# A four-layer graph network: scattering expert results by node, an earlier first slot, and layer 2's norm and table rows on other engines

**Profile.** One profiled execution on the slowest core, in us unless ns is written; L12 is line 12 of the kernel. 1 busy time (PEld: TensorE's weight loads), 2 busy tenths in 40 slices (PEclk: granted clock), 3 DMA queues, 4 the chain that ended last, 5 costly groups with the idle time before them and its releaser, 6 DMA issues.

```text
span 1509.9 us, 18546 instructions
## 1 busy us (share of the span) xinstructions
PE 1372.5 (91%) x6325; PEld 1080.5 (72%) x6325; DVE 856.1 (57%) x1462; ACT 494.2 (33%) x839; POOL 417.1 (28%) x527
## 2 busy tenths in 40 slices
PE   6889999999999999879994997499999979999994
PEld 4658787888888888668883686366666657878883
DVE  7766524414514223333334758688989856996554
ACT  7870313222222222332221311045555433322220
POOL 1001000000130000023233413588888833432111
PEclk9999899999999999989997999799999999999997
DMA  3010101122221212454446201378777751100111
GB/s 114 1 71 29 70 29 64 56 84 77 91 84 50 91 49 101 151 188 129 124 124 235 93 22 56 126 246 256 248 246 249 231 173 35 43 21 23 48 49 35
DMA packets 61599, 159.02 MB, mean 105 GB/s; under 512 B 9616, under 2 KB 10128, under 8 KB 58832
## 3 DMA queue, kind: packets, MB, share of 16 engines
q1 hardware_dynamic: 43040, 99.47, 18.8%
q0 software_dynamic: 18480, 58.48, 12.8%
HBM read 120.41 MB, written 37.51 MB: 105 GB/s over the span
## 4 chain that ended last, share of the span: by engine, by line
PE 67%; DVE 10%; POOL 8%; DMA 8%; issue 4%; ACT 2%; SPq 0%; POOLq 0%; DVEq 0%; ACTq 0%
PE banks L2048 11%; PE banks L2024 10%; PE banks L2026 10%; PE banks L2025 10%; PE banks L2012 3%; PE banks L1976 3%; POOL gathered_more L828 3%; POOL gathered L828 3%; PE banks L2088 3%; PE banks L2089 3%; PE banks L2090 3%; DMA gathered<-x_table,src_index 2%; POOL edge_attr_split L819 2%; DMA gathered_more<-x_table,src_index 1%; PE banks L1887 1%
## 5 line engine op out<-in xcount | busy, mean ns | idle before, releaser
L2048 PE MATMUL banks<-h_split,adj_src_dst 128*128 128x512 f32 x800 | 184.6, 393 | 6.2 <-ACT agg_nodes L1017 6.2
L2048 PEld LDWEIGHTS banks<-h_split,adj_src_dst 128*128 128x128 f32 x800 | 151.9, 190 | 38.3 <-ACT agg_nodes L1017 6.7
L2024 PE MATMUL banks<-w_first,x_agg_split 128*128 128x512 f32 x400 | 156.9, 392 | 2.7 <-DVE x_agg_split L1627 1.7
L2025 PE MATMUL banks<-w_first,x_agg_split 128*128 128x512 f32 x400 | 155.8, 390 | 0.0
L2026 PE MATMUL banks<-w_first,x_agg_split 128*128 128x512 f32 x400 | 155.8, 389 | 0.0
L2024 PE MATMUL banks<-w_hi,split 128*128 128x512 f32 x320 | 132.4, 414 | 11.0 <-DVE split L1761 5.9
L2026 PE MATMUL banks<-w_hi,split 128*128 128x512 f32 x320 | 128.1, 400 | 0.0
L2025 PE MATMUL banks<-w_lo,split 128*128 128x512 f32 x320 | 127.9, 400 | 0.0
L1429 DVE TENSOR_TENSOR h_nodes<-banks,bias_first 128x512 f32<-128x512 f32 x40 | 27.7, 691 | 133.6 <-PE banks L2026 133.6
L776 POOL DMA_INDIRECT slot_gathered<-h_rows,slot_rows x23 | 23.1, 1003 | 277.5 <-PE banks L2070 141.4
L2191 PE MATMUL banks<-w_edge_split,edge_attr_split 128*128 128x512 f32 x157 | 80.5, 513 | 20.2 <-POOL edge_attr_split L819 20.1
(11 more groups left out here) (285 smaller groups left out, 3025.2 us busy)
## 6 DMA issues: line engine op xcount, KB each, us to landing
h_rows<-h_nodes SPq DMA_DIRECT2D x40, 256.0 KB, 2.0
agg_rows<-agg_nodes SPq DMA_DIRECT2D x40, 256.0 KB, 2.0
edge_attr_raw<-in_edge_attr_dram SPq DMA_DIRECT2D x40, 256.0 KB, 2.7
w_stage<-in_w_dram SPq DMA_DIRECT2D x9, 1024.0 KB, 5.0
w_routed_raw<-in_w_dram SPq DMA_DIRECT2D x8, 1024.0 KB, 7.0
w_raw<-in_w_dram SPq DMA_DIRECT2D x32, 256.0 KB, 3.8
slot_outputs<-slot_out SPq DMA_DIRECT2D x23, 256.0 KB, 3.6
x_for_residual<-x_spill SPq DMA_DIRECT2D x20, 256.0 KB, 2.6
```

The source lines that it names most:

```text
L2024: nc.tensor.matmul(out, xh[:, c], wh[:, k, :], start=start and k == 0, stop=False)
L2025: nc.tensor.matmul(out, xh[:, c], wl[:, k, :], start=False, stop=False)
L2048: last = nc.tensor.matmul(psum_bank[2 + m % 2], adj_src_dst[:, k, n * P:(n + 1) * P], h_split[:, half, k], start=k == 0 and half == 0, sto ...
```

**Old kernel.**

| | before |
|---|---|
| median of 3 runs | 1509.45 us (1503.99 to 1513.76) |
| profiled execution | 1511.84 us, span 1509.9 us |
| TensorE busy | 1372.5 us (91%) |
| VectorE busy | 856.1 us (57%) |
| ScalarE busy | 494.2 us (33%) |
| GpSimd busy | 417.1 us (28%) |
| chain that ended last | PE 67%, DVE 10%, POOL 8%, DMA 8%, issue 4%, ACT 2% |

**Computes.**

```python
def sage_conv(h, W_l, b_l, W_r):
    aggr = segment_sum(h[src], dst) * inv_deg
    return aggr @ W_l + b_l + h @ W_r
# layer 1: each expert e: h = relu(sage_conv(h, ...)) twice
sel = take_along_axis(expert_outputs, top_i)          # the two chosen experts
x = layernorm(x + sum(sel * top_v))
# layer 2
h = x @ W_self.T + mean_of_neighbours(x) @ W_neigh.T + bias
x = layernorm(x + layernorm(h) * gamma + beta)
# layer 3 starts with
msg = relu(x[src] + edge_attr @ W_edge + b_edge)
```

**Change tried.** A table entry for each slot row becomes a record of four words: the row to gather, the place of the result (node, plus 1280 for the second choice; a row of its own for empty entries) and the gate. ReLU takes the gate as its scale, and GpSimd scatters each slot's result to its place. The reading back is a plain load. Slot 0 is transposed and split within the last expert's aggregation, the loads of the routed weights stand between the stores of the aggregate. The norm at the end of layers 1 and 2 becomes a ScalarE activation with scale rstd and bias -mean*rstd (two more small GpSimd operations each), the table rows are added on VectorE, and some small splits of weights stand earlier on VectorE.

```diff
 # sync: loads, stores
-                    for q in range(5):
-                        load_routed(q)
+                    load_routed(0)
+                    load_routed(1)
                 for n in range(NT):
                     store_agg(e * NT + n)
+                    if n in (0, 1, 2) and e + 1 == NE:
+                        load_routed(n + 2)
...
-            for q in range(5, 2 * NE):
-                load_routed(q)
+            load_routed(5)
+            load_routed(6)
...
-            for s_ in range(SLOTS):
-                sp.wait_ge(slot_out_ready, s_ + 1)
-                sp.dma_start(slot_out_rows[:, s_, :], slot_out[:]).then_inc(slot_out_stored, 16)
+            load_routed(7)
+            back = slot_outputs[0:2 * NP, :].rearrange("(j n p) f -> n p j f", j=2, n=NT)
+            sp.wait_ge(slot_out_stored, 16 * SLOTS)
+            for n in range(NT):
+                need(sp, rows_back_loaded[n % 2], 16 * (n // 2))
+                need(sp, gated_added, 2 * (n - 3))
+                sp.dma_start(rows_back[:, n % 4], back[n]).then_inc(rows_back_loaded[n % 2], 16)
...
 # gpsimd
+            def slot_scatter(s_):
+                g.wait_ge(slot_out_ready, s_ + 1)
+                g.indirect_dma_start(slot_outputs[:, :], bass.IndirectOffsetOnAxis(ap=slot_records[:, s_, 1:2], axis=0),
+                                     slot_out[:], None).then_inc(slot_out_stored, 16)
             for s_ in range(SLOTS):
... the two gathers of slot s_
+                if s_ >= 3:
+                    slot_scatter(s_ - 3)
+            for s_ in range(SLOTS - 3, SLOTS):
+                slot_scatter(s_)
-            for n in range(3):
-                gather_back(n)
             for n in range(NT):
+                g.tensor_tensor(shift_of_rows[:, n % 2, 0:1], bn_mean_var[:, n % 2, 0:1], consts[:, 3:4], ALU.mult)
                 rstd(n, n % 2, N_L1)
-                if n + 3 < NT:
-                    gather_back(n + 3)
+                shift(n, n % 2, N_L1)
-                g.tensor_tensor(table_rows[:, n % 2], x_nodes[:, n, :], b_edge_row[:], ALU.add).then_inc(table_rows_ready, 1)
+            for n in range(NT):
+                rstd(n, n % 2, N_L2)
+                g.tensor_tensor(outer_shift[:, n % 2, 0:1], outer_mean_var[:, n % 2, 0:1], consts[:, 3:4], ALU.mult)
+                rstd_outer(n, n % 2)
+                g.tensor_tensor(outer_shift[:, n % 2, 1:2], outer_shift[:, n % 2, 0:1], outer_rstd[:, n % 2, 1:2], ALU.mult).then_inc(outer_shift_done, 1)
 # scalar
-                nc.scalar.activation(slot_out[:], slot_out[:], ACT.Relu).then_inc(slot_out_ready, 1)
+                nc.scalar.activation(slot_out[:], slot_out[:], ACT.Relu, scale=record_gate[:, s_, 2:3]).then_inc(slot_out_ready, 1)
+            def x2_norm(n):
+                nc.scalar.activation(x_nodes[:, n, :], gated_rows[:, b], ACT.Identity, bias=shift_of_rows[:, b, 1:2],
+                                     scale=rstd_of_rows[:, b, 1:2]).then_inc(layer_output_ready, 1)
+            def x3_norm(n):
+                nc.scalar.activation(x_nodes[:, n, :], z2[:, b], ACT.Identity, bias=outer_shift[:, b, 1:2],
+                                     scale=outer_rstd[:, b, 1:2]).then_inc(layer_output_ready, 1)
             for n in range(4, NT):
                 x_agg2_hi(n)
+                x3_norm(n - 2)
 # vector
-                nc.vector.scalar_tensor_tensor(gated_rows[:, n % 2], rows_back[:, n % 4, 0], gate_of[:, 0, n:n + 1], x_nodes[:, n, :], ALU.mult, ALU.add)
+                nc.vector.tensor_tensor(gated_rows[:, b], rows_back[:, n % 4, 0], x_nodes[:, n, :], ALU.add).then_inc(gated_added, 1)
...
-                    l2_norm(n - 2, b)
+                    table(n - 2)
+            def table(n):
+                v.wait_ge(layer_output_ready, N_L2 + n + 1)
+                need(v, table_rows_stored[n % 2], 16 * (n // 2))
+                nc.vector.tensor_tensor(table_rows[:, n % 2], x_nodes[:, n, :], b_edge_row[:], ALU.add).then_inc(table_rows_ready, 1)
 # tensor
                 for n in range(NT):
                     aggregate_hidden(e * NT + n)
+                    if e + 1 == NE and n == 5:
+                        slot_transpose(0)
```

More of the change, by code:

```diff
@@ L234, in build @@
         outer_rstd = keep("outer_rstd", [P, 2, 2])
+        outer_shift = keep("outer_shift", [P, 2, 2])
         flag = keep("flag", [1, 2], I32)
@@ L242, in build @@
         gather_index = keep("gather_index", [P, 1], I32)
[L243 to L246, removed]
+        slot_records = keep("slot_records", [P, SLOTS, 4], I32)
+        shift_of_rows = keep("shift_of_rows", [P, 2, 2])
         slot_place = keep("slot_place", [1, 2, SLOTS + 1], I32)
@@ L293, in build @@
         product = at(ROUTE + 2752, "product", [P, NT, NE])
-        sums = at(ROUTE + 2912, "sums", [P, 2, 2, NT])
+        sums = at(ROUTE + 2912, "sums", [P, 2, NT])
         node_int = at(ROUTE + 3072, "node_int", [P, NT], I32)
@@ L298, in build @@
         place_f32 = at(ROUTE + 3232, "place_f32", [1, 3, SLOTS + 1])
-        no_rows = at(ROUTE + 3552, "no_rows", [P, SLOTS], I32)
+        slot_of = at(ROUTE + 3552, "slot_of", [P, 2, NT], I32)
+        no_records = at(ROUTE + 3648, "no_records", [P, SLOTS, 4], I32)
+        records = at(ROUTE, "records", [P, 2, NT, 4], I32)
         w_routed = [at(ADJ2_AT + i * 2 * NE * MAT, f"w_routed_{i}", [P, NE, 2 * KT * D], F32R) for i in (0, 1)]
@@ L322, in build @@
         agg_rows = nc.dram_tensor("agg_rows", [NE * NP, D], F32)
-        slot_table = nc.dram_tensor("slot_table", [P * SLOTS, 1], I32)
-        slot_outputs = nc.dram_tensor("slot_outputs", [P * SLOTS, D], F32)
+        slot_table = nc.dram_tensor("slot_table", [P * SLOTS, 4], I32)
+        slot_outputs = nc.dram_tensor("slot_outputs", [2 * NP + P * SLOTS, D], F32)
         w3_upper = at(ADJ_AT, "w3_hi", [P, 8 * KT, D], F32R)
@@ L370, in build @@
         W_EX = 2 * NE
-        BACK = [16 * sum(n % 4 == i // 2 for n in range(NT)) for i in range(8)]
         F_L1, F_EX, F_L2 = NT, 2 * NT, (2 + NE) * NT
@@ L379, in build @@
         B_MLP1 = NT
+        CHOSEN = 8 + 2 * NE * (NE - 1)
         GEN_T, GEN_U, GEN_M = RT, RT - 1, sum(not whole(t) for t in range(RT))
@@ L383, in build @@
         GEN_G = ET // 4
-        GEN_EA, GEN_GA = 16 * (ET // 8), 16 * (ET // 8) + BACK[0]
+        GEN_EA, GEN_GA = 16 * (ET // 8), 16 * (ET // 8)
         x_loaded = sem("x_loaded")
@@ L434, in build @@
         norm_rstd = sem("norm_rstd")
+        norm_shift = sem("norm_shift")
         layer_output_ready = sem("layer_output_ready")
@@ L505, in build @@
         slot_rows_loaded = sem("slot_rows_loaded")
-        slot_gathered_h = [sem(f"slot_gathered_h_{i}") for i in range(2)]
-        slot_gathered_agg = [sem(f"slot_gathered_agg_{i}") for i in range(2)]
+        slot_gathered_h = sem("slot_gathered_h")
+        slot_gathered_agg = sem("slot_gathered_agg")
         slot_agg_transposed = sem("slot_agg_transposed")
@@ L520, in build @@
         x1_reloaded = [sem(f"x1_reloaded_{i}") for i in range(2)]
+        rows_back_loaded = [sem(f"rows_back_loaded_{i}") for i in range(2)]
         gated_added = sem("gated_added")
@@ L530, in build @@
         outer_rstd_done = sem("outer_rstd")
+        outer_shift_done = sem("outer_shift")
         block = ctx.enter_context(nc.Block())
@@ L617, in _, with reload_x1 @@
                              b1[e, 1].partition_broadcast(P)).then_inc(expert_bias_first_loaded, 16)
-            slot_out_rows = slot_outputs.rearrange("(p s) f -> p s f", p=P)
-            for s_ in range(SLOTS):
-                sp.wait_ge(slot_out_ready, s_ + 1)
-                sp.dma_start(slot_out_rows[:, s_, :], slot_out[:]).then_inc(slot_out_stored, 16)
-            for n in range(0, NT, 2):
+            load_routed(7)
+            def reload_x1(n):
                 need(sp, x1_reloaded[n // 2 % 2], 16 * (n // 4))
                 sp.dma_start(x_nodes[:, n:n + 2, :], x1_spill[:, n:n + 2, :]).then_inc(x1_reloaded[n // 2 % 2], 16)
+            back = slot_outputs[0:2 * NP, :].rearrange("(j n p) f -> n p j f", j=2, n=NT)
+            sp.wait_ge(second_linear_done, SLOTS)
+            reload_x1(0)
+            sp.wait_ge(slot_out_stored, 16 * SLOTS)
[3 more added lines that the diff above has]
+                sp.dma_start(rows_back[:, n % 4], back[n]).then_inc(rows_back_loaded[n % 2], 16)
+                if n % 2 == 0 and n + 2 < NT:
+                    reload_x1(n + 2)
             sp.wait_ge(slot_out_stored, 16 * SLOTS)
@@ L635, in _ @@
             for n in range(NT):
-                if n == NT - 1:
+                if n == NT - 2:
                     sp.wait_ge(first_linear_done, R_L2 + NT)
@@ L723, in _ @@
             g.memset(consts[:, 1:2], -0.5).then_inc(constants, 1)
-            g.memset(consts[:, 2:4], 1.0).then_inc(constants, 1)
-            g.wait_ge(constants, 6)
+            g.memset(consts[:, 2:3], 1.0).then_inc(constants, 1)
+            g.memset(consts[:, 3:4], -1.0).then_inc(constants, 1)
```

(132 more changed lines are left out.)

78 lines of the change are left out of this document (27 added, 51 removed).

**Outcome.** Run time went down by 1.0%.

The changed kernel takes 1493.53 us (median of 4 runs, 1491.91 to 1495.35) against 1508.3 us before (4 runs, 1503.99 to 1513.76): a ratio of 0.9897, 95% interval 0.9876 to 0.9918, 14.8 us less. The profiled execution took 1494.62 us with a span of 1492.9 us, against a span of 1509.9 us before: 17.0 us less in the spans. Cut at three events that both traces have, the spans come apart like this (us; each number is the difference of two start times in the traces, the end of the last slot matmul taken as its start plus 0.39).

A forecast was written before the change was run, and what follows sets the result against it. Bound in turn by TensorE (slot loop), loads and single-buffered gathers (around its start) and VectorE (layer 2). Terms 11 - 1 + 7 + 9 = 26 us off 1509.45 give 1483 us, range 1467 to 1503 us.

The forecast's parts named there:

- The start of the slots: 590 to 674 us, TensorE idle 14.8 us in two stretches: spread loads and early slot 0 gain 11 us.
- The slot loop: 674 to 806 us, TensorE full at 6.4 us a slot: result buffer's 5.9 to 6.5 us just hidden, 1 us lost.
- The fear that each scatter waits behind two gathers: Slot loop: scatters land after 7.5 us, slots take 9.8 us, 78 us lost, about 1561 us; chance of slower 0.09.
- The reading back: 806 to 853 us: plain loads without GpSimd issue, ten norms of 0.57 us off VectorE; 7 us gained.
- Layer 2: Tiles at VectorE's 8.3 us: table addition off GpSimd gains 8 us, small splits leaving the tail 1 us.

The follow-up runs named there:

- the three variants: The changed kernel with layer 2's weight copies behind all ten tiles (1485.23 us), layer 1's norm on VectorE (1491.87 us), or table rows on GpSimd (1501.26 us).
- the five variants: Each the changed kernel with one edit: weight copies later 1485.23 us, norm on VectorE 1491.87, table rows on GpSimd 1501.26, loads unspread 1502.84, slot 0 late 1501.73.

**Why the prediction was right in direction and range, and where it missed.**

The prediction added up four terms to 26 us and forecast 1483 us; 14.8 us came (1493.5 us). Three terms held about their size, one turned round.

**The start of the slots: 11 us forecast, 8.3 measured** as the gain up to the last slot matmul, where the slot loop adds nothing. The reason was right: five weight loads stood ahead of the aggregate's stores, and slot 1's gathers began only when slot 0 had been transposed behind the aggregation. One reading was wrong: the idle 8.5 us of TensorE between 648 and 674 us were put down to gathers and to the last weights, but they are gathers alone (7.12, 1.11 and 0.30 us). And the sum didn't see a wait that the change brings in: the copies that split the last three routed weight matrices now stand one slot later in ScalarE's order, behind slots 1 to 3 instead of 0 to 2, and the fourth slot's product, which waited for no weights before, stands still for 4.3 us until the last split is done, its low half on VectorE included. From the first aggregate matmul of the last expert to the transposes of slot 5 (counted from 0) the kernel before takes 93.0 us (593.33 to 686.34) and the changed one 83.9, a gain of 9.1 (82.9 to 84.0 in the traces of the three variants that don't differ from it up to there). Of the two halves, with only slot 0 early it takes 91.5 us, with only the loads spread 90.4: gains of 1.5 and 2.6 us, and with either half undone the kernel loses 7 to 8 us (ratios 0.9952 and 0.9946 against 0.9897). That looks as if the halves paid only together, but both runs kept the later place of the splits and waited 4.1 and 3.3 us for the last weights. Without that wait, by an estimate from these traces, the halves would gain some 5.6 and 5.9 us alone and 13.4 together, so that they nearly add up; no run shows it.

**The slot loop: 1 us of loss forecast, none measured.** TensorE is busy 123.67 of 124 us there. The fear that each scatter waits behind two gathers and lands after 7.5 us, which would have made the kernel slower (1561 us), didn't come true: scatters landed after 3.1 us in the median, and the ring of bias, ReLU, issue and scatter, about 5.5 us (0.69 + 0.72 + 0.96 + 3.1), stayed below the slot's 6.33 us.

**The reading back: 7 us of gain forecast, 4.0 us of loss measured. This is the step that failed, and it is the main reason why 15 us came and not 26.** The prediction counted bytes, GpSimd's issues and VectorE's norms; it didn't ask what stood behind the rows in the queue of loads that they moved to, or what ScalarE does between the tiles. Layer 2's weights are issued behind the last row load, at 824.6 us instead of 817.6, while ScalarE comes to their first copy at 820.8 us instead of 834.8. It waits 12.8 us there, with the tiles' copies and norms behind it. With these two copies put behind the ten tiles and nothing else changed, the kernel took 1485.23 us (ratio 0.9835, 0.9811 to 0.9859), about 9 us less than the changed kernel (0.0062 of 1508.3), and the stretch gains 5.7 us on the kernel before, near the 7 forecast. The norm's move to ScalarE is not the cause: with layer 1's norm back on VectorE the kernel took 1491.87 us (ratio 0.9903), and ScalarE waited 11.7 us for the same load. That a wait stops everything behind it shows in the fifth tile: its shift was ready at 824.8 us, and its norm ran at 835.4 us, right behind the copy. The Trainium skill (PSUM — Partial Sum Buffer, "Engine vs sequencer instructions") says that the queues of ScalarE, VectorE and GpSimd are strict FIFO, which means that they keep the order of their instructions; the trace agrees.

**Layer 2: 9 us forecast, 8.3 measured** from the third bias addition to the last table store, and about 1.6 us more because that store lands after 2.02 us instead of 3.60; it is no longer issued behind another store, and no run tests that alone. The reason was right. The 1568 ns of the first affine step were a mean over ten tiles: beside GpSimd's addition of the table rows it took 1.75 to 1.78 us in eight of them, and 0.75 us in the first two, which have no addition beside them. The changed kernel takes 751 ns. Before:

```profile
891.60 0.75 DVE L1653 SCALAR_TENSOR_TENSOR z<-y,bn_mean_var,bias_gamma_beta 128x512 f32<-128x512 f32 x1 [0.70 <-POOL rstd L743]
...
927.33 1.28 POOL L805 TENSOR_TENSOR table_rows<-x_nodes,b_edge 128x512 f32<-128x512 f32 x1
...
927.38 1.77 DVE L1653 SCALAR_TENSOR_TENSOR z<-y,bn_mean_var,bias_gamma_beta 128x512 f32<-128x512 f32 x1 [0.70 <-POOL rstd L743]
```

With the addition alone put back on GpSimd the step takes 1.71 us and the kernel 1501.26 us, about 6.6 us more than the changed one. So most of layer 2's gain comes with the addition's move: by the pace, a tile in 8.11 us with the addition on GpSimd and in 7.48 without, and by the end of the stage, where with it two additions of 1.25 us in a row stand ahead of the last store. The norm that left VectorE and the small splits that left the end are what else the change moved there; no run takes their share apart. The Trainium skill (SBUF — State Buffer, "Who interferes with whom") says that a VectorE instruction with two SBUF inputs contends with a GpSimd instruction that reads SBUF, and that the port pair they share is an exclusive lock. The traces agree on who contends: both affine steps have two such inputs, and only the one beside the addition (1.28 us) grows, by about 1 us.

The last 2.9 us of the spans' difference lie after the table store has landed, in the part that the change leaves alone. They are no effect that these traces can show: from that landing to the end it is 537.7 us before and 534.8 changed, and between 531.4 and 537.7 us in the traces of the five variants.

**What to carry to other kernels.**

When transfers move to another queue, list what stands behind them there and when its readers come to need it: here a load issued 7 us later met a reader that came 14 us earlier, and a wait that the sum didn't have turned the stage's gain into a loss. A copy that isn't needed soon belongs behind the work that sets the pace, not between its pieces. And a change in two halves may bring in a wait that belongs to neither: before judging a half by the run without the other, compare that run's waits with those of the kernel before.

**What the runs showed of the hardware.**

- A scatter of 128 rows of 2 KB from GpSimd lands after 3.1 us in the median with two gathers of the same size issued 1.3 and 2.5 us ahead of it in its queue; those take 3.3 and 3.5 us, a plain store of the same bytes took 3.6 us in the kernel before.
- GpSimd's small operations pay the contention too. The power for the reciprocal root, on 128 x 1, takes 0.54 us while VectorE is idle and 1.00 us while VectorE adds two SBUF tiles:

```profile
816.43 1.00 POOL L757 TENSOR_TENSOR rstd<-rstd,consts 128x1 f32<-128x1 f32 x1
...
818.46 0.54 POOL L757 TENSOR_TENSOR rstd<-rstd,consts 128x1 f32<-128x1 f32 x1
```

  With layer 2's weight copies out of the way, the norm that goes over GpSimd and ScalarE had a round trip of 7.07 us for two tiles in flight, where VectorE's work for them is 5.8 us (twice 0.69 + 0.69 + 0.69 + 0.18 + 0.66).
- The affine step and the addition aren't quite one after the other: the step took 1.77 us when it started 0.05 us after the addition of 1.28 us, where the wait and its own 0.75 us would make 1.98 us.
